# Choosing tokens in a two-layer transformer kernel: where the rows' moments are taken, how many places normalised rows have, and how the biases are loaded

## The chip, the cores and the metric

The kernel runs on one core of a Trainium2 chip. The metric is the device time of one execution in microseconds; the time before is the median of three runs. All engines of the core (TensorE = PE, VectorE = DVE, ScalarE = ACT, GpSimd = POOL, SyncE = SP, which here issues nearly all DMAs) run their own instruction lists and meet at semaphores.

## The reference

The input x is [16, 256, 128] in f32: 16 batches of 256 rows of 128 channels, 4096 rows or 32 tiles of 128 rows. Four residual blocks follow one another:

```
x = x + layernorm(attn0(layernorm(x)))   # 16 heads, three attentions mixed by a gate
x = x + layernorm(ffn0(layernorm(x)))    # 32 experts, each chooses 8 rows of a batch
x = x + layernorm(attn1(layernorm(x)))   # 8 heads on latent keys and values
x = x + layernorm(ffn1(layernorm(x)))    # 8 experts, each row chooses 2, and a shared one
```

The change lies in ffn0 and, for the moments, in attn0. What ffn0 computes:

```
logits = x @ gate_w.T + gate_b             # [16, 256, 32]
probs  = softmax(logits, axis=rows)        # over the 256 rows of a batch
vals, idx = top_k(probs over rows, 8)      # 8 rows for each of 32 experts
merged = sum_k vals[k] * x[idx[k]]         # [16, 32, 128]
h = gelu([merged, 1] @ w1)                 # per expert [129, 512]
o = [h, 1] @ w2                            # per expert [513, 128]
out[idx[k]] += vals[k] * o
```

Here x is the layer-normalised input: each row needs its mean and its variance (its moments) and (variance + eps) to the power -0.5.

## The kernel before

The kernel is a row of phases, each with its own lists for the engines, with a barrier of all engines between them: a front, `phase_attend0` (attn0), `phase_ffn0` (ffn0), `phase_attend1` and `phase_moe`. The residual stream `resid` stays in SBUF as 32 tiles [128 rows, 128 channels], two for each batch.

**phase_attend0** goes in turns, one for each batch, each with 24 slots (`SLOTS`). A turn attends for batch b, projects for batch b+1 and finishes batch b-1. Its order is written out by hand: `PLAN` says in which slot which task runs, and each engine goes through the same slots in its own list. A unit of attention (24 in a turn) passes through scores on PE, maximum on DVE (L965), exponential on ACT (L1084), normalisation on POOL (L831, a slot later), transposes on PE (L1216, three slots later) and values. Scores have two PSUM banks, so scores of unit u wait until the maximum of unit u-2 has been taken. In slot 16 (`ADD_Y`) DVE runs `add_y(b-1)`: it normalises the output y (L925) and adds it to `resid` (L930). The moments of y and POOL's two instructions on them (L855, L857) come some slots earlier. The last turn attends and follows, but no longer projects; a drain finishes batch 15.

**phase_ffn0** chooses tokens in four quads (`QUADS`) of four batches, 8 tiles each. For a quad: `moments(q)` on DVE (L1452, L1456), two instructions on POOL (L1405, L1407), `normalize(q)` on DVE (L1466) into `xn[:, q % 2]`, `turned(q)` on PE (transposes, L1623) with two copies on ACT (L1555), `scored(q)` on PE (L1631), then on DVE logits (L1476) and maximum (L1478), the exponential on ACT (L1561), and on DVE (L1482 to L1490) the sum's reciprocal, the probabilities, their eight largest and their removal, which gives `pick`. `picked(q)` (L1640) transposes the picks, ACT copies them (L1569), and `gathered(q)` (L1646 to L1650, recorded at L1615) multiplies the normalised rows with them; ACT stores the result in `merged` (L1564, L1571). `keep_streaming(n)` (L1652) issues n matmuls of 128x512 whose result nothing reads; each stands as two in the profile. `xn` has two places, so `normalize(2)` waits for the gathering of quad 0. All matmuls made by the helper `mm` stand at L1615.

Beside it SP loads weights from the start: `w1` and `w2` of each step of four experts, 1 MiB each, five or six slots ahead. After three steps' weights it waits for POOL, which clears `w1b`, `w2b` and `merged` after quad 0's instructions (L1409 to L1411), and then loads the biases with 8 DMAs of 16 partitions each: rows 16 to 31 of each 32 stay zero. The expert loop (`STEPS0` = 8) is `hidden`, bias on DVE (L1495), Gelu on ACT (L1576), `transposed` (L1687), copy on DVE (L1503), `output`, bias on DVE (L1507), store by SP (L1367). `o` has two places: step n's addition waits for the store of step n-2. `w1` of step n+6 is loaded after `hidden(n)`, `w2` of step n+5 after `output(n)`; these and the stores share SP's one queue.

## Time and profile before

| what | us |
|---|---|
| median of 3 runs (1699.53 to 1707.07) | 1704.97 |
| the profiled execution | 1713.84 |
| its span in the trace | 1711.7 |
| PE busy | 1589.4 (93%) |
| DVE busy | 1227.4 (72%) |
| ACT busy | 1056.1 (62%) |
| POOL busy | 818.6 (48%) |

The span is what the trace covers; the execution's own time is 2.1 us longer. The first attention ends at 1098.9 us, ffn0's instructions start at 1100.5 us. The page cuts the span into 40 slices of 42.8 us; a digit is the busy share in tenths, and `PEclk` the granted clock of TensorE in tenths of full speed:

```profile
PE   6699999999999999999999999788399997999997
PEclk9899999999999999999999999988579999999999
GB/s 168 146 69 73 50 66 75 51 63 74 55 63 70 58 63 70 57 65 69 60 61 71 60 63 52 95 233 194 1 2 2 2 3 1 1 13 7 13 7 13
```

The 26th to 28th slices hold ffn0: PE less busy, a lower clock, and the only stretch with much DMA. A line of the timeline gives the start, the duration from the first to the last of the instructions merged in it, engine, source line, operation, what it writes and reads, and how many; in brackets the idle time of the engine before it and who ended that. A line of the windows gives busy time and instruction count of each engine.

### The profile page before, as it was taken

Reading aid. Unit: us, or ns where it says so; the run is one execution under the profiler, and the core shown is the slowest. Engines: PE = TensorE matmul, PEld = TensorE weight load, DVE = VectorE, ACT = ScalarE, POOL = GpSimd, SP = SyncE. Lnnn points to the kernel's source line nnn. Section 1 sums busy time; section 2 is a strip of 40 time slices with the busy share of each in tenths; the row PEclk is TensorE's granted clock in tenths of the full one; section 3 lists DMA queues with packets and bytes.
Section 4 is the critical chain, followed back from the end, with each engine's and each line's share of the span. In section 5 each row is a group of like instructions: output and inputs, shape, how many; then the busy total and the mean of one; then the engine's idle time right before and its main releaser. Section 6 shows DMA issues by size and latency. Waiting matters only on the chain. (4 is left out here: it accounts for less than half of the span.)

```text
span 1711.7 us, 36446 instructions
## 1 busy us (share of the span) xinstructions
PE 1589.4 (93%) x11306; PEld 1095.5 (64%) x11306; DVE 1227.4 (72%) x5067; ACT 1056.1 (62%) x3708; POOL 818.6 (48%) x921
## 2 busy tenths in 40 slices
PE   6699999999999999999999999788399997999997
PEld 4466766676766766766766766445277775566664
DVE  6577788787787788778778777554457875566765
ACT  2277777787787777777777777421667775323331
POOL 2555555556556555556656655411636675100101
PEclk9899999999999999999999999988579999999999
DMA  5523223223222222222222222285000000000000
GB/s 168 146 69 73 50 66 75 51 63 74 55 63 70 58 63 70 57 65 69 60 61 71 60 63 52 95 233 194 1 2 2 2 3 1 1 13 7 13 7 13
DMA packets 77840, 100.96 MB, mean 59 GB/s; under 512 B 27177, under 2 KB 35922, under 8 KB 77202
## 3 DMA queue, kind: packets, MB, share of 16 engines
q1 hardware_dynamic: 77266, 98.11, 21.7%
q8 instruction: 93, 1.52, 0.4%
q14 instruction: 97, 0.79, 0.2%
q10 hardware_dynamic: 384, 0.52, 0.1%
HBM read 33.03 MB, written 6.82 MB: 23 GB/s over the span
## 5 line engine op out<-in xcount | busy, mean ns | idle before, releaser
L1084 ACT ACTIVATE at_p<-at_p,at_nm 128x256 f32<-128x256 f32 (+1 forms) x1024 | 455.7, 448 | 207.1 <-DVE at_nm L965 207.1
L831 POOL TENSOR_TENSOR at_p<-at_p,at_rz 128x512 f32<-128x512 f32 x384 | 399.6, 1042 | 355.4 <-DVE at_rz L972 351.3
L1124 PE MATMUL at_psS<-at_kk,at_qT 128*128 128x512 f32 (+1 forms) x1024 | 403.5, 496 | 3.8 <-DVE at_kk L898 3.2
L965 DVE CUSTOM_DVE_ANT_0 at_p<-at_psS,at_e_mask 128x256 f32<-128x256 f32 (+1 forms) x1024 | 312.6, 352 | 96.1 <-PE at_psS L1124 95.4
L1216 PEld LDWEIGHTS at_psT<-main_ident,at_p 128*128 128x128 f32 x1536 | 186.9, 141 | 98.8 <-issue 55.1
L1216 PE MATMUL at_psT<-main_ident,at_p 128*128 128x128 f32 x1536 | 232.8, 274 | 9.1 <-ACT l_pT L729 7.1
L1084 ACT ACTIVATION_READ_ACCUMULATOR at_p<-at_p,at_nm 128x1 f32 x1024 | 194.9, 190 | 0.0
L1124 PEld LDWEIGHTS at_psS<-at_kk,at_qT 128*128 128x128 f32 x1024 | 164.9, 191 | 28.6 <-issue 14.8
L2232 ACT ACTIVATE moe_s<-moe_ps,moe_e_b 128x512 f32<-128x512 f32 x80 | 55.0, 687 | 164.5 <-PE moe_ps L2392 164.4
L2392 PE MATMUL moe_ps<-main_xT_all,moe_e_w 128*128 128x512 f32 x320 | 151.8, 606 | 0.0
L1124 PE MATMUL at_psM<-at_nqT,l_w_q 96*128 96x256 f32 x512 | 131.8, 386 | 3.7 <-ACT at_kst L1033 3.0
L1124 PEld LDWEIGHTS at_psM<-at_nqT,l_w_q 96*128 96x128 f32 x512 | 97.6, 193 | 50.4 <-issue 35.9
L1867 POOL TENSOR_TENSOR at_p<-at_p,at_rz 128x512 f32<-128x512 f32 (+3 forms) x128 | 89.4, 724 | 79.0 <-DVE at_rz L1955 79.0
L1987 ACT ACTIVATE at_p<-at_psS,at_nm 128x32 f32<-128x32 f32 (+7 forms) x256 | 94.5, 388 | 29.9 <-DVE at_nm L1928 27.3
L1124 PE MATMUL at_psM<-at_xT,at_e_w_k 128*128 128x256 f32 x384 | 99.5, 390 | 6.3 <-DVE at_xT L956 5.7
L728 DVE COPY l_pT<-at_psT 128x512 f32<-128x512 f32 x128 | 87.8, 686 | 21.1 <-PE at_psT L1216 21.1
L851 POOL TENSOR_TENSOR at_qst<-at_rc,at_rsn 128x512 f32<-128x512 f32 x64 | 81.4, 1272 | 44.7 <-DVE at_rsn L890 44.6
L1124 PE MATMUL at_psO<-l_pT,l_val 128*32 128x256 f32 (+1 forms) x2048 | 96.5, 329 | 0.0
L2392 PEld LDWEIGHTS moe_psY<-moe_e_w,moe_hT 128*128 128x128 f32 x512 | 66.9, 194 | 37.2 <-issue 23.0
L851 POOL TENSOR_TENSOR at_kst<-at_rc,at_rsn 128x512 f32<-128x512 f32 x64 | 81.6, 1275 | 18.5 <-DVE at_rsn L890 18.5
L2392 PEld LDWEIGHTS moe_ps<-main_xT_all,moe_e_w 128*128 128x128 f32 x320 | 56.8, 194 | 48.5 <-issue 44.9
L2200 POOL TENSOR_TENSOR moe_var<-moe_mv,moe_eps 128x4 f32<-128x4 f32 x8 | 1.6, 200 | 177.7 <-DVE moe_mv L2317 177.7
(315 smaller groups left out, 3035.9 us busy)
## 6 DMA issues: line engine op xcount, KB each, us to landing
at_qT<-at_qst SPq DMA_DIRECT2D x504, 64.0 KB, 2.0
at_kk<-at_kst SPq DMA_DIRECT2D x384, 64.0 KB, 2.0
ffn_w<-w SPq DMA_DIRECT2D x16, 1024.0 KB, 10.7
ks_dram<-l_pT SPq DMA_DIRECT2D x12, 256.0 KB, 4.1
at_ksb<-ks_dram SPq DMA_DIRECT2D x16, 192.0 KB, 2.7
main_resid<-x SPq DMA_DIRECT2D x8, 256.0 KB, 4.6
out<-moe_out SPq DMA_DIRECT2D x8, 256.0 KB, 2.0
moe_e_w<-m_w SPq DMA_DIRECT2D x3, 640.0 KB
```

The source lines that it names most:

```text
L728: return copy(pT[:, k % 2, j0, :, 128:384], bank.rearrange("p (a x) -> p a x", a=2))
L831: nc.gpsimd.tensor_tensor(pv, pv, rz[:, r, 0:n_].unsqueeze(2).to_broadcast([128, n_, 512 // n_]), ALU.mult).then_inc(norm_ready, 1)
L851: nc.gpsimd.tensor_tensor(dst, rc[:, turn % 2, :].rearrange("p (a t) -> p a t", a=2), rsn[:, turn % 2, :].rearrange("p (a t) -> p a t", a= ...
L965: nc.vector.tensor_tensor_reduce(p[:, s % P_RING, w * i:w * i + w], psS[:, s % 2, w * i:w * i + w], mask[:, 256 - w:256], -1.0, FLT_MAX, A ...
L1084: last = nc.scalar.activation(seg, seg, ACT.Exp, bias=nm[:, r, i:i + 1], scale=-1.0, accum_out=z[:, r, i:i + 1])
L1124: return nc.tensor.matmul(out, lhsT, rhs, start=start, stop=stop, skip_group_check=True)
L1216: last = nc.tensor.transpose(psT[:, u % 2, 128 * i:128 * i + 128], p[:, r, 128 * i:128 * i + 128], ident[:])
L1867: last = nc.gpsimd.tensor_tensor(pv, pv, rz[:, r, i::2].unsqueeze(2).to_broadcast([128, 2, at.stop - at.start]), ALU.mult)
L1987: last = nc.scalar.activation(p[:, r, h, to], psS[:, 2 * (s % 2) + h, at], ACT.Exp, bias=nm[:, r, 2 * h + i:2 * h + i + 1], accum_out=z[:, ...
L2200: nc.gpsimd.tensor_tensor(var[:], mv[:, :, 1], eps[:], ALU.add).then_inc(s_var, 1)
L2232: nc.scalar.activation(s1[:, n % 2, :], ps1[:, n % 2, :], ACT.Silu, bias=b1[:, n:n + 1]).then_inc(s_silu, 1)
L2392: return nc.tensor.matmul(out, lhsT, rhs, start=start, stop=stop, skip_group_check=True)
```

## The change

- In the first attention's turns, after `add_y` has updated the two tiles of batch b (0 to 14), DVE takes their moments (`row_moments`), and POOL turns the variances into factors in slot 17. They are kept in `row_mv` and `row_rstd` until ffn0, where only the last batch's moments are still taken.
- Normalised rows get a third place, in the buffer of `hT`, which the choice doesn't use: quads 0, 1, 2 are normalised, turned and scored ahead of the loop, quad 3 in it.
- The biases come as whole arrays [128, 8, ...] with their zero rows: two DMAs, no clearing and no wait for it.
- The filler matmuls go from 7 and 3 calls to 3 at the start, and from 3, 3, 2 to 2, 2, 2 in the loop. ACT's exponential now waits for the picks of the quad before (they share a buffer).

```diff
@@ phase_attend0, POOL
+                        if s == t.ADD_Y + 1 and t.mode in ("body", "last"):
+                            of_rows = slice(2 * t.b - 2, 2 * t.b)
+                            pool.wait_ge(row_mv_ready, t.b)
+                            nc.gpsimd.tensor_tensor(row_var[:, of_rows], row_mv[:, of_rows, 1], eps[:, 0:2], ALU.add).then_inc(row_var_ready, 1)
+                            pool.wait_ge(row_var_ready, t.b)
+                            nc.gpsimd.tensor_tensor(row_rstd[:, of_rows], row_var[:, of_rows], halfneg[:, 0:2], ALU.pow).then_inc(row_rstd_ready, 1)
@@ phase_attend0, DVE, end of add_y
+                    if b < B - 1:
+                        row_moments(b)
+                def row_moments(b):
+                    dve.wait_ge(row_mv_ready, b)
+                    for i in range(2):
+                        last = nc.vector.bn_stats(row_stats[:, i, :], resid[:, 2 * b + i, :])
+                    last.then_inc(row_stats_ready, 1)
+                    dve.wait_ge(row_stats_ready, b + 1)
+                    for i in range(2):
+                        last = nc.vector.bn_aggr(row_mv[:, 2 * b + i, :], row_stats[:, i, :])
+                    last.then_inc(row_mv_ready, 1)
@@ phase_ffn0, SP
-                        sp.wait_ge(bias_zero, 1)
                         for dst, src in ((w1b, "w1_bias"), (w2b, "w2_bias")):
-                            for j in range(4):
-                                sp.dma_start(dst[32 * j:32 * j + B], io[src][B * j:B * j + B]).then_inc(rows_loaded, 16)
+                            sp.dma_start(dst[:], io[src]).then_inc(rows_loaded, 16)
@@ phase_ffn0, POOL
-                for q in range(QUADS):
...
-                    if q == 0:
-                        nc.gpsimd.memset(w1b[:], 0.0)
-                        nc.gpsimd.memset(w2b[:], 0.0).then_inc(bias_zero, 1)
-                        nc.gpsimd.memset(merged[:], 0.0).then_inc(merged_zero, 1)
+                pool.wait_ge(s_mv, 1)
+                nc.gpsimd.tensor_tensor(var[:, NT - 2:], mv[:, NT - 2:, 1], eps[:, 0:2], ALU.add).then_inc(s_var, 1)
+                pool.wait_ge(s_var, 1)
+                nc.gpsimd.tensor_tensor(rstd[:, NT - 2:], var[:, NT - 2:], halfneg[:, 0:2], ALU.pow).then_inc(s_rstd, 1)
+                nc.gpsimd.memset(merged[:], 0.0).then_inc(merged_zero, 1)
@@ phase_ffn0, DVE
-                moments(0)
                 normalize(0)
+                normalize(1)
+                moments_of_last_batch()
+                normalize(2)
                 for q in range(QUADS):
-                    if q + 1 < QUADS:
-                        moments(q + 1)
...
-                    if q + 1 < QUADS:
-                        normalize(q + 1)
+                    if q == 2:
+                        normalize(3)
@@ phase_ffn0, ACT
                 turned(0)
-                act.wait_ge(merged_zero, 1)
+                turned(1)
                 for q in range(QUADS):
                     act.wait_ge(s_nmax, q + 1)
+                    if q:
+                        act.wait_ge(s_pick, q)
...
-                    if q + 1 < QUADS:
-                        turned(q + 1)
+                    if q in (0, 2):
+                        turned(2 + q // 2)
@@ phase_ffn0, PE
-                keep_streaming(7)
-                turned(0)
-                scored(0)
                 keep_streaming(3)
+                for q in range(3):
+                    turned(q)
+                    scored(q)
                 for q in range(QUADS):
-                    if q + 1 < QUADS:
-                        turned(q + 1)
+                    if q == 2:
+                        turned(3)
                     picked(q)
-                    if q + 1 < QUADS:
-                        scored(q + 1)
+                    if q == 2:
+                        scored(3)
                     gathered(q)
                     if q + 1 < QUADS:
-                        keep_streaming(3 if q + 2 < QUADS else 2)
+                        keep_streaming(2)
```

## Rows read from the trace of the kernel before

**Rows 1.** Windows, first attention: span, busy us of PE, PEld, DVE, ACT, POOL, clock, DMA, GB/s.

```profile
140.00:1075.00 935.00, 924.49 (x6395) 641.85 (x6397) 741.14 (x3190) 709.23 (x2615) 544.59 (x529) 1.00 0.26 63
```

**Rows 2.** Timeline of a middle turn: start us, us, engine, line, what, [idle before].

```profile
638.96 0.08 DVE L965 DVE_READ_ACCUMULATOR2_ANT at_nm<- 128x1 f32 x1
...
641.08 1.13 PE L1124 MATMUL at_psS<-at_kk,at_qT 128*128 128x512 f32 x2
...
642.24 0.42 DVE L965 CUSTOM_DVE_ANT_0 at_p<-at_psS,at_e_mask 128x256 f32<-128x256 f32 x1 [1.27 <-PE at_psS L1124]
```

**Rows 3.** Timeline of the last turn, same place.

```profile
1075.73 0.30 PEld L1124 LDWEIGHTS at_psS<-at_kk,at_qT 128*128 128x128 f32 x2 [0.20 <-DVE at_nm L965]
```

**Rows 4.** Timeline, end of the first attention: moments and normalisation of y.

```profile
1096.01 0.48 DVE L912 BATCH_NORM_STATS2 at_ystats<-at_psM 128x6 f32<-128x128 f32 x2
...
1096.53 0.25 DVE L917 BATCH_NORM_AGGREGATE at_ymv<-at_ystats 128x2 f32<-128x6 f32 x2
...
1097.87 0.60 DVE L925 TENSOR_SCALAR at_yn<-at_y,at_ymv,at_yrstd 128x128 f32<-128x128 f32 x2 [1.09 <-POOL at_yrstd L857]
```

**Rows 5.** Timeline, start of the choice.

```profile
1100.54 9.06 PE L1615 MATMUL ffn_bank<-main_xT_all,main_ident 128*128 128x512 f32 x14 [4.90 <-PEq L2487]
...
1104.87 3.51 POOL L1409 MEMSET ffn_w1b<- 128x4096 f32 x1
...
1104.96 6.51 DVE L1466 TENSOR_SCALAR ffn_xn<-main_resid,ffn_mv,ffn_rstd 128x128 f32<-128x128 f32 x8 [2.11 <-POOL ffn_rstd L1407]
...
1111.52 1.09 PE L1623 MATMUL ffn_bank<-main_ident,ffn_xn 128*128 128x128 f32 x8 [1.93 <-DVE ffn_xn L1466]
...
1113.34 1.08 PE L1631 MATMUL ffn_bank<-ffn_xTq,cho_e_gate_w 128*32 128x256 f32 x8 [0.73 <-ACT ffn_xTq L1555]
```

**Rows 6.** Timeline, second quad of the choice.

```profile
1115.74 2.14 DVE L1466 TENSOR_SCALAR ffn_xn<-main_resid,ffn_mv,ffn_rstd 128x128 f32<-128x128 f32 x8 [0.30 <-POOL ffn_rstd L1407]
...
1120.21 0.64 PE L1631 MATMUL ffn_bank<-ffn_xTq,cho_e_gate_w 128*32 128x256 f32 x8
...
1120.78 1.97 PE L1615 MATMUL ffn_bank<-ffn_h,ffn_xn 128*128 128x32 f32 x16
...
1122.58 2.82 PE L1615 MATMUL ffn_bank<-main_xT_all,main_ident 128*128 128x512 f32 x6
```

**Rows 7.** Timeline, last quad of the choice and first expert matmuls.

```profile
1137.78 3.62 PE L1615 MATMUL ffn_bank<-ffn_h,ffn_xn 128*128 128x32 f32 x16
...
1137.90 0.48 DVE L1476 TENSOR_SCALAR ffn_h<-ffn_bank,cho_e_gate_b 128x256 f32<-128x256 f32 x1 [1.50 <-PE ffn_bank L1631]
...
1141.08 0.43 DVE L1490 TENSOR_TENSOR ffn_pick<-ffn_h 128x256 f32<-128x256 f32 x1
...
1144.27 0.38 PE L1640 MATMUL ffn_bank<-main_ident,ffn_pick 128*128 128x128 f32 x2
...
1145.12 1.97 PE L1615 MATMUL ffn_bank<-ffn_h,ffn_xn 128*128 128x32 f32 x16 [0.46 <-ACT ffn_h L1569]
...
1147.55 3.40 PE L1615 MATMUL ffn_bank<-ffn_w,ffn_merged 128*32 128x512 f32 x16 [0.46 <-ACT ffn_merged L1571]
```

**Rows 8.** Windows, choice and expert loop, columns as in rows 1.

```profile
1101.00:1118.40 17.40, 14.74 (x40) 6.22 (x40) 14.02 (x52) 1.67 (x4) 9.06 (x7) 0.75 1.01 367
...
1118.40:1131.00 12.60, 10.21 (x74) 6.79 (x73) 11.05 (x54) 3.76 (x9) 2.36 (x4) 1.00 1.00 124
...
1149.50:1166.20 16.70, 12.67 (x188) 7.03 (x180) 7.02 (x12) 2.99 (x5) 0.00 (x0) 0.97 0.88 308
...
1107.00:1110.00 3.00, 2.60 (x7) 0.81 (x5) 3.00 (x4) 0.00 (x0) 3.00 (x3) 1.00 1.05 388
...
1113.00:1116.00 3.00, 2.66 (x10) 1.04 (x11) 1.84 (x13) 0.76 (x3) 1.84 (x2) 0.51 1.05 386
```

**Rows 9.** Timeline, expert loop, step 3.

```profile
1163.02 1.08 PE L1615 MATMUL ffn_bank<-ffn_w,ffn_hT 128*32 128x128 f32 x32 [0.83 <-issue]
...
1166.23 0.29 DVE L1507 TENSOR_TENSOR ffn_o<-ffn_bank,ffn_w2b 128x128 f32<-128x128 f32 x1 [3.30 <-DMA o_dram<-ffn_o]
```

More of the change, by code:

```diff
@@ L674, in phase_attend0 @@
         yn = ph.sb("yn", [128, 2, C])
+        row_stats = ph.sb("row_stats", [128, 2, 6])
         psS = ph.ps("psS", [128, 2, 512])
@@ L701, in phase_attend0 @@
             "ystats_ready", "ymv_ready", "yvar_ready", "yrstd_ready", "yn_ready", "resid_ready"))
+        row_stats_ready, row_mv_ready, row_var_ready, row_rstd_ready = (S("row_" + n) for n in ("stats", "mv", "var", "rstd"))
+        row_mv, row_var, row_rstd = g["row_mv"], g["row_var"], g["row_rstd"]
         Q_DMAS, K_DMAS = 16, 12
@@ L1622, in turned @@
                         for i in range(4):
-                            last = nc.tensor.transpose(tokens(k)[:, 128 * i:128 * i + 128], xn[:, q % 2, 4 * k + i, :], ident[:])
+                            last = nc.tensor.transpose(tokens(k)[:, 128 * i:128 * i + 128], normal_rows(q)[:, 4 * k + i, :], ident[:])
                         last.then_inc(s_psT, 1)
@@ L2553, in lay_out @@
         of_group = rows.reshape(STEPS0, 4, 1, -1).transpose(1, 2, 0, 3)
-        a[name] = c(np.broadcast_to(of_group, (4, B) + of_group.shape[2:])).reshape(4 * B, STEPS0, -1)
+        of_rows = np.zeros((4, GROUP0) + of_group.shape[2:], np.float32)
+        of_rows[:, 0:B] = of_group
+        a[name] = of_rows.reshape(4 * GROUP0, STEPS0, -1)
     a["wq1T"] = c(i["L1_attn_wq"].reshape(C, 8, HD1).transpose(2, 1, 0))
```

44 lines of the change are left out of this document (21 added, 23 removed).

## The prediction

> **What bounds the kernel now.** I read the page's first two parts, then the busy time in windows, then the timeline of three places. In the first attention (everything up to 1098 us) TensorE is the bound: from 140 to 1075 us it is busy 924.49 of 935 us at the full clock (1.00), while DVE has 741.14 and POOL 544.59 [rows 1]. The reader is to see that small extra work on DVE or POOL is free there wherever TensorE does not wait for it.
>
> The stage of the change starts at 1100.5 us. There TensorE is at no bound: it runs filler matmuls and waits for chains through DVE, POOL and ACT. I measure the choice by T0, the start of the first expert matmul, now 1147.55 [rows 7]. It spans 47.0 us. The expert loop behind it is partly paced by DMA: the output addition of step 3 sat 3.30 us until a store landed, and starts at 1166.23 [rows 9]. The profiled execution took 1713.84 us (span 1711.7), 8.9 us or 0.5% over the median 1704.97. I work out a difference in the former and take it from the latter.
>
> **Moments in the attention's turns.** 15 batches (0 to 14) get two bn_stats and two bn_aggr on DVE. The same four, on y, run from 1096.01 to 1096.78: 0.77 us [rows 4]. That is 11.6 us of DVE. POOL gets an addition and a power; the identical pair made DVE wait 1.09 us [rows 4], so 16.4 us of POOL. On the path each lies between 0 and its whole, 28 us together. I look at who waits: the turn at 637 us has the new work right after the addition to the residual. Behind it, DVE's masked maximum of unit 16 is read out at 638.96, and TensorE starts the scores of unit 18, which need it, only at 641.08: 2.0 us of room against 0.77. DVE then idles 1.27 us before 642.24 and so has caught up [rows 2]. POOL's pair stands in slot 17 behind a rotation, and comes after DVE's moments in time, since its normalisation in that slot already waits for DVE's slot 17; POOL idles 390 of 935 us [rows 1]. In the last turn there are no projections to cover it: at 1075.73 TensorE's weight load already waited 0.20 us for this same maximum [rows 3]. I charge 0.8 us once, and nothing in the other 14. If the cover were gone, each turn would cost 0.8 to 1.9.
>
> **Start of the choice.** Now: DVE takes moments(0), waits 2.11 us for POOL's power, and from 1104.96 the 8 normalisations took 6.51 us, because POOL cleared the bias buffers beside them; elsewhere the same 8 take 2.14 [rows 5, 6]. TensorE transposes quad 0 at 1111.52 [rows 5]. After: normalisation can start at 1100.5 and is done at 1102.7, quad 1 at 1104.9. TensorE is held by its own filler, though: 3 calls, that is 6 matmuls at 0.86 us each. (0.86: 14 of them took 9.06 us with the first ones at half clock [rows 5], against 0.47 for 6 in 2.82 at full clock [rows 6]; twice 0.43.) So the first transposes start at 1100.5 + 5.2 = 1105.7, 5.8 us earlier. DVE has the last batch's moments (0.8) and quad 2 behind it (2.14, plus up to 1.1 for POOL's one remaining clearing): done by 1109.
>
> **Three quads at once.** Transposes to scores of one quad are 1.82 us start to start (1111.52 to 1113.34 [rows 5]), scores 0.64 at full clock [rows 6]: 2.5 per quad. Three give 1113.2. DVE's chain from logits to picks is 1137.90 to 1141.51 = 3.6 us [rows 7]; quad 0's starts at 1109.0, so picks are ready at 1112.7, before TensorE wants them.
>
> **The loop.** Picks transposed to gathering starts 0.85 (1144.27 to 1145.12), gathering to filler 1.8 (1120.78 to 1122.58), 4 filler matmuls 1.9: 4.55 per quad [rows 6, 7]. DVE's 3.6 fits within, and its waits change hands: ACT's exponential of quad 1 now stands behind the copy of quad 0's turned picks, 1114.05, which still gives picks at 1116.8 for 1117.75. So picked(0) 1113.2, picked(1) 1117.75, then turned(3) at 1122.3, picked(2) 1123.4, scores(3), gathering(2) 1124.75, filler until 1128.45. DVE's last chain starts at 1124.8 and ends at 1128.4, level with it. picked(3) at 1128.45, and from there to T0 as now, 1144.27 to 1147.55 = 3.3 [rows 7]: T0 = 1131.7. The choice gains 15.8 us.
>
> **Bias loads.** Removed: POOL's clearings (3.51 us the larger [rows 5]) and 8 DMAs of 16 partitions, 1.31 MB; SP's queue no longer waits for POOL. Added: 2 DMAs over 128 partitions, 2.62 MB. The first six weight loads (1.05 MB each, from their shapes) were through at 1118.4; the biases then moved at 124 GB/s for 12.6 us [rows 8]. Full-width loads move at 388 [rows 8]. The bounds of the new ones are these two rates, 6.8 us and 21 us; I take 6.8, as the new DMAs have the shape of the weight loads. The Trainium skill (SBUF — State Buffer, Door 1: The DMA port swizzle) says that bandwidth goes by how many of 16 ports the partitions reach; 16 neighbouring ones reach 4. By it, an estimate of a quarter of 435 = 109 GB/s goes with the 124 seen, and 128 rows get the full rate.
>
> **Where the loads then bind.** After: biases done 1125.2, five loads at 2.7 us each to 1138.7, the last five (w1(6), w2(5), w1(7), w2(6), w2(7)) to 1152.2, if issued in time, which they are (T0 + 13 = 1145 for the last). Now the same five, 1149.5 to 1166.2, moved 308 x 16.7 = 5.1 MB, and step 3's addition went exactly at their end [rows 8, 9], since the store that it waits for shares their queue. So step 3 comes at 1152.2, not when TensorE has its output ready, which now is at 1164.1 = T0 + 16.6 [rows 9] and would be 1148.3. The gain that reaches the end is 1166.23 - 1152.2 = 14.0, and 3.9 us of TensorE's earliness is lost to DMA. That also covers up to 3.9 us of errors above. From there I take all as now.
>
> **Sum.** -14.0 + 0.8 = -13.2 us: 1700.6 for the profiled execution, 1691.8 for the median. I forecast 1692, with 1686 to 1698 as its own range: the three runs spread over 7.5 us, and the loads may let through 2 us more or less.
>
> **Rivals.**
> *The clock falls in the choice.* The granted clock was 1.00 in 1107 to 1110 and 0.51 in 1113 to 1116, after a stretch of 3 us in which TensorE had little but 1.09 us of transposes [rows 5, 8]. The change takes 7 filler calls to 3 at the start and 3 to 2 in the loop, and puts three quads of transposes and narrow scores in a row. At half clock gathering is 3.62 for 1.97, 4 filler matmuls 3.4 for 1.9, scores 1.08 for 0.64 [rows 5 to 7], transposes at most 1.1 more. Only in the three quads: 4.6 us, nearly all inside the 3.9 of cover. All through: 4.6 + 3 x 3.1 + 1.5 + 1.65 = 17 us, T0 = 1148.7, gain gone: 1706. Against it: the loop keeps TensorE some 80% busy with fillers, and with that 1118.4 to 1131 had 1.00 [rows 8]. Half of it would give 1698.
> The Trainium skill (TensorE: Matmul & The Clock Gate, Part 4: PE-mode transpose) says that transposes do not count as activity for the full clock; this speaks for that rival, and the fall at 1113 agrees.
>
> *The biases stay slow.* At 124 GB/s they end at 1139.5, the five last loads at 1166.5, and the first bias addition waits 6 us. Step 3 then comes where it is now: 1706. It needs the width not to matter.
>
> *The attention pays* (the other side). If slot 16's maximum and POOL's next normalisation are late in every turn, the bill is 15 x (0.77 + 1.09) = 27.9 us, less 14.0: 1718.9. It decides from 0.94 us per turn. For it: TensorE shows next to no idle time, so that each delay beyond its room is paid in full; against it stands the room of 2.0 us.
>
> *The loads never bind*, if the store lands ahead of the later weights: gain 1166.23 - 1148.3 = 17.9, time 1687.9.
>
> *The change does nothing here*: only if the old first chain had been hidden, which its idle times exclude.
>
> **Chances.** Forecast 0.60 (faster 0.57, same 0.03). Clock 0.16 (0.05, 0.10, 0.01). Slow biases 0.06 (same 0.05, slower 0.01). Attention 0.06 (same 0.03, slower 0.03). Loads never bind 0.10 (faster). Nothing 0.02 (same). Together faster by over 0.5% 0.72, within 0.5% 0.23, slower 0.05; 0.5% (8.5 us) is what a measurement of this kernel can tell from no change. The range 1684 to 1704 leaves out the worst of the clock, slow biases and attention.
>
> **What would show it.** First quad transposed about 5.2 us after the stage's start; the exponential of quad 0 some 9.5 us after it; T0 31 us after it; DMA at 388 GB/s without a dip from 1102 to 1138; step 3's addition behind a DMA wait near 51.7 us after the start; granted clock 1.00 from 6 us on. The first attention ends under 1 us later. I am wrong if it ends more than 3 us later, if the clock is 0.5 over more than 8 us of the choice, or if the expert loop takes back more than 4 us.

## Result and the profile after

The kernel after took 1696.20 us in the median of 20 runs (1690.86 to 1700.11), the kernel before 1707.31 us beside it (20 runs, 1699.53 to 1711.87). The ratio is 0.9933, with a 95% interval from 0.9923 to 0.9943: 11.1 us less. Forecast were 13.2 us less and 1692 us, with a range from 1684 to 1704. The sign, the place and the time lie inside the forecast; the saving is 2 us smaller and its make-up is in part another, as shown below.

The profiled execution of after took 1693.05 us. The first two parts of its page, cut to what is read:

```profile
span 1690.9 us, 36430 instructions
...
PE 1572.1 (93%) x11288; PEld 1085.8 (64%) x11288; DVE 1224.4 (72%) x5067; ACT 1054.8 (62%) x3708; POOL 818.2 (48%) x943
...
PEclk9799999999999999999999999989589999999999
```

POOL has 943 instructions, 921 in before. The page alone shows little else: no engine's share tells of an edit that shortens a chain of waits. So I cut both kernels' timelines at the same nine marks. The stage of the choice starts at S, 1100.50 us before and 1102.54 after; T0 is the start of the first expert matmul. I took a second profile of each kernel, unchanged, and it turned out to be needed:

| stretch (us) | before | before, second profile | after | after, second profile |
|---|---|---|---|---|
| start to the first addition to the residual | 193.38 | 193.37 | 195.15 | 193.61 |
| from there to the last turn's addition | 881.02 | 880.92 | 881.00 | 880.93 |
| from there to S | 26.10 | 26.10 | 26.39 | 26.39 |
| S to T0 | 47.05 | 44.39 | 32.44 | 32.44 |
| T0 to step 3's output addition | 18.68 | 18.02 | 18.83 | 18.83 |
| from there to the eight products | 14.21 | 14.01 | 14.45 | 14.25 |
| the products | 8.41 | 5.36 | 5.55 | 5.70 |
| from there to the second attention | 40.77 | 40.26 | 39.09 | 38.94 |
| second attention | 214.90 | 214.74 | 211.87 | 212.73 |
| experts behind it | 267.18 | 267.23 | 266.13 | 267.58 |
| span | 1711.7 | 1704.4 | 1690.9 | 1691.4 |

The first pair of profiles differs by 20.8 us, the second by 13.0 us, the medians by 11.1 us. Of the 7.8 us by which the first pair differs more, 7.3 lie between the two profiles of before, which are one program.

**The choice.** The next fence is the timeline of after from S to the first expert steps (start in us, us, engine, line, operation, tiles and shapes, count, and in brackets the idle time ahead and what ended it). It answers [rows 5 to 7] and [rows 9].

```profile
1102.58 5.46 PE L1636 MATMUL ffn_bank<-main_xT_all,main_ident 128*128 128x512 f32 x6 [4.93 <-PEq L2508]
1102.58 4.20 DVE L1484 TENSOR_SCALAR ffn_xn<-main_resid,main_row_mv,main_row_rstd 128x128 f32<-128x128 f32 x16 [1.64 <-PEq L2508]
...
1107.37 2.63 DVE L1484 TENSOR_SCALAR ffn_hT<-main_resid,main_row_mv,main_row_rstd 128x128 f32<-128x128 f32 x8
...
1107.83 1.14 PE L1644 MATMUL ffn_bank<-main_ident,ffn_xn 128*128 128x128 f32 x8
...
1110.26 1.09 PE L1644 MATMUL ffn_bank<-main_ident,ffn_xn 128*128 128x128 f32 x8
...
1112.65 1.09 PE L1644 MATMUL ffn_bank<-main_ident,ffn_hT 128*128 128x128 f32 x8
...
1115.94 1.97 PE L1636 MATMUL ffn_bank<-ffn_h,ffn_xn 128*128 128x32 f32 x16 [0.46 <-ACT ffn_h L1590]
1117.75 3.27 PE L1636 MATMUL ffn_bank<-main_xT_all,main_ident 128*128 128x512 f32 x4
...
1123.71 1.96 PE L1636 MATMUL ffn_bank<-main_xT_all,main_ident 128*128 128x512 f32 x4
...
1131.64 0.44 PE L1661 MATMUL ffn_bank<-main_ident,ffn_pick 128*128 128x128 f32 x2
...
1134.98 3.35 PE L1636 MATMUL ffn_bank<-ffn_w,ffn_merged 128*32 128x512 f32 x16 [0.47 <-ACT ffn_merged L1592]
...
1148.30 0.29 DVE L1525 TENSOR_TENSOR ffn_o<-ffn_bank,ffn_w2b 128x128 f32<-128x128 f32 x1 [1.44 <-DMA o_dram<-ffn_o]
...
1153.81 0.29 DVE L1525 TENSOR_TENSOR ffn_o<-ffn_bank,ffn_w2b 128x128 f32<-128x128 f32 x1 [3.50 <-DMA o_dram<-ffn_o]
...
```

The reader is to see four things. DVE normalises the 16 tiles of two quads in 4.20 us at the very start, with no moments and no power in front of them. The transposes of the three quads follow one another 2.4 us apart from 1107.83, 5.3 us behind S, right behind the filler. The filler at 1117.75 took 3.27 us, where the same four at 1123.71 took 1.96: the clock had fallen 16 us behind S. And step 3's output addition waits 3.50 us for a store, as it did before [rows 9].

**The attention.** The same place of a middle turn as in [rows 2]:

```profile
639.87 0.49 DVE L948 BATCH_NORM_STATS2 at_row_stats<-main_resid 128x6 f32<-128x128 f32 x2
640.39 0.25 DVE L952 BATCH_NORM_AGGREGATE main_row_mv<-at_row_stats 128x2 f32<-128x6 f32 x2
...
642.84 1.12 PE L1146 MATMUL at_psS<-at_kk,at_qT 128*128 128x512 f32 x2
644.00 0.42 DVE L987 CUSTOM_DVE_ANT_0 at_p<-at_psS,at_e_mask 128x256 f32<-128x256 f32 x1 [0.62 <-PE at_psS L1146]
644.36 0.71 POOL L866 TENSOR_TENSOR main_row_rstd<-main_row_var,at_halfneg 128x2 f32<-128x2 f32 x1
```

DVE's idle time ahead of the masked maximum fell from 1.27 us to 0.62: the 0.7 us of new work came out of DVE's slack. TensorE's scores of unit 18 start at 642.84 for 641.08, and these 1.76 us are the later start of this whole execution (the first addition came at 195.15 for 193.38), so they came no later in the turn. From the first turn's addition to the last turn's the kernel took as long as before, within 0.1 us.

**The transfers.** Windows of both kernels at the time of the bias loads (span, busy us of PE, PEld, DVE, ACT, POOL with counts, granted clock, DMA share, GB/s); first after, then the second profile of before:

```profile
1111.00:1121.00 10.00, 8.09 (x51) 4.66 (x50) 7.42 (x25) 3.85 (x10) 0.00 (x0) 0.86 1.07 397
1121.00:1131.00 10.00, 9.03 (x60) 6.28 (x59) 4.38 (x15) 3.58 (x10) 0.00 (x0) 0.97 1.01 403
1131.00:1141.00 10.00, 8.17 (x76) 4.36 (x78) 2.64 (x5) 3.23 (x5) 1.80 (x1) 0.83 1.05 386
1141.00:1151.00 10.00, 7.46 (x128) 4.46 (x123) 4.92 (x9) 1.79 (x3) 0.00 (x0) 1.00 1.05 389
```

```profile
1111.00:1121.00 10.00, 8.51 (x32) 4.15 (x32) 8.69 (x41) 2.42 (x6) 1.84 (x2) 0.66 1.17 338
1121.00:1131.00 10.00, 8.71 (x63) 5.88 (x63) 8.54 (x46) 3.14 (x8) 2.10 (x4) 1.00 0.91 130
```

After has no dip; before falls to 130 GB/s for the ten microseconds of its narrow bias loads, at a DMA share of 0.91: the engines were occupied and moved little.

### The profile page after: what moved, and what is told of

Same layout as the page of the kernel before. It is cut to its first block and busy times, and to the rows that moved or that the text cites. A ratio compares the mean times of both kernels' runs of the same rounds, so it can differ in the third digit from the quotient of the medians.

```text
span 1690.9 us, 36430 instructions
## 1 busy us (share of the span) xinstructions
PE 1572.1 (93%) x11288; PEld 1085.8 (64%) x11288; DVE 1224.4 (72%) x5067; ACT 1054.8 (62%) x3708; POOL 818.2 (48%) x943
## 5 line engine op out<-in xcount | busy, mean ns | idle before, releaser
L854 POOL TENSOR_TENSOR at_qst<-at_rc,at_rsn 128x512 f32<-128x512 f32 x64 | 81.3, 1270 | 43.5 <-DVE at_rsn L899 43.4
```

The source lines that it names most:

```text
L854: nc.gpsimd.tensor_tensor(dst, rc[:, turn % 2, :].rearrange("p (a t) -> p a t", a=2), rsn[:, turn % 2, :].rearrange("p (a t) -> p a t", a= ...
```

## The experiments

The theory going in was the prediction's own: start of the choice and loop save time up to T0, the biases take 6.8 us of DMA, and step 3's store is what binds behind T0. Rivals: another bound behind T0, the clock, the biases' width. Twelve experiments ran, beside runs of before. Ratios are to before, with 95% intervals; kernels that ran at different times are compared through before. An interval of 0.002 either way is 3.4 us, so differences of a few us between two kernels are often not clear of noise, and a mark in a single profile holds for that execution.

### The same kernel again

No edit.

> The changed kernel once more, as the measure beside the next three. All times in these expectations count from the start of ffn0's instructions. In the first look T0 (first expert matmul) came at 32.4 us, step 3's output addition at 51.3, the end of the expert loop at 65.7, and the eight products after it took 5.6 us at the full clock where the kernel before took 8.4 at half. Theory: the first three are fixed by the program and repeat within 1.5 us; the last is the clock's luck and may be 8.4 here. Rival: the 2.9 us are part of the change and repeat. Ratio 0.993 expected.

Measured: 1695.66 us, ratio 0.992 (0.99 to 0.9941); T0 at S + 32.44 and step 3 at S + 51.27, both as in the first profile. T0 came at S + 32.4 in the two experiments on six output places below as well, which leave the choice as it is: after's choice repeats.

### Before again

No edit of before; a second profile, and what two equal kernels read as.

> The kernel before once more, for a second profile. The two spans of before and changed kernel differ by 20.8 us, the medians by 11. Times count from the start of ffn0's instructions. Theory (T0 and step 3 are the program's, the rest is where TensorE's clock falls and rises, which differs between executions): T0 at 47.05 and step 3's addition at 65.7 within 1 us; the stretches products (8.4), spread to the next phase (40.8) and second attention (214.9) may each come out 1 to 3 us shorter. Rival: the first profile is typical, all repeats within 1 us, and the 20.8 us are real while the timed runs lose them elsewhere.

Measured: ratio 0.9991 (0.998 to 1.0002), span 1704.4 us against 1711.7. T0 is at S + 44.39, not 47.05. The timeline says why:

```profile
1137.65 1.97 PE L1615 MATMUL ffn_bank<-ffn_h,ffn_xn 128*128 128x32 f32 x16
1139.45 1.96 PE L1615 MATMUL ffn_bank<-main_xT_all,main_ident 128*128 128x512 f32 x4
...
1144.78 1.92 PE L1615 MATMUL ffn_bank<-ffn_w,ffn_merged 128*32 128x512 f32 x16 [0.47 <-ACT ffn_merged L1571]
```

The gathering of quad 2 took 1.97 us here and 3.62 in the execution that I predicted from [rows 7]: that one was at half clock from 37 to 43 us behind S, this one at full clock from 19 to 63. The products behind the expert loop were at half clock there (8.41 us) and not here (5.36). So 2.7 us of the choice and 3.1 us of the products, which the first profile of before holds, belong to one execution and not to the program: I had expected T0 to repeat within 1 us. A third execution of the same choice, in the experiment with four output places, had T0 at S + 46.05 and half clock from 39 to 42 us. Before's T0 is thus a spread of 44.4 to 47.1, and what a part of the change saves up to T0 is uncertain by as much.

### The biases as before, the rest as after

```diff
-    sp.dma_start(dst[:], io[src]).then_inc(rows_loaded, 16)
+    for j in range(4):
+        sp.dma_start(dst[32 * j:32 * j + B], io[src][B * j:B * j + B]).then_inc(rows_loaded, 16)
```

with SP's wait for the clearing ahead of it, and POOL's two clearings behind the last batch's factors.

> The changed kernel, but the biases loaded as before: cleared on POOL (after the last batch's factors), then 8 DMAs of 16 partitions. Theory (narrow DMAs run at 124 GB/s, and the loop is paced by loads): 1.31 MB take some 12 us instead of 6.8 for 2.62, SP waits 1 to 3 us for POOL, so the last load ends 6 to 8 us later; T0 within 1 us of 32.4 but for 2 us more where the clearing blocks DVE's third normalisation; step 3's addition at 57 to 59 instead of 51.3; time 5 to 7 us over the changed kernel, ratio 0.997. Rival (the bias loads are hidden): step 3 stays within 1.5 us of 51.3 and the time is that of the changed kernel.

Measured: 1701.85 us, 0.9947 (0.9931 to 0.9963), some 6 us more than after beside it. T0 came at S + 38.73, which the theory missed: it had T0 at 31.4 to 35.4. Step 3 came at S + 56.56, half a microsecond ahead of what it had. The timeline shows two causes for the late T0, neither of them the width of a load:

```profile
1105.65 5.90 DVE L1488 TENSOR_SCALAR ffn_hT<-main_resid,main_row_mv,main_row_rstd 128x128 f32<-128x128 f32 x8
...
1118.32 3.76 PE L1640 MATMUL ffn_bank<-main_xT_all,main_ident 128*128 128x512 f32 x4
...
1122.96 3.63 PE L1640 MATMUL ffn_bank<-ffn_h,ffn_xn 128*128 128x32 f32 x16 [0.46 <-ACT ffn_h L1594]
```

DVE's third normalisation took 5.90 us beside POOL's clearings, against 2.63 in after; and the clock was 0.50 from 16 to 29 us behind S, so that fillers and the gathering took nearly twice their time. In after it was low for 3 us at that place. Of the 6.3 us the hold makes 1.4: quad 0's gathering starts at S + 14.8 for 13.4. The other 4.9 are clock. That the clearing brought the clock down is not shown: the next experiment clears nothing and has nearly the same stretch of half clock.

The Trainium skill (SBUF — State Buffer, Who interferes with whom) says that a DVE instruction in a two-port mode and a GpSimd instruction shut each other out for the whole instruction. 5.90 us against 2.63 for the same eight operations agrees, and so does the 6.51 of [rows 5] against 2.54 in the kernel "Only the bias part of the change", which is before without this clearing.

### Narrow bias loads of the new bytes

```diff
-    sp.dma_start(dst[:], io[src]).then_inc(rows_loaded, 16)
+    for j in range(8):
+        sp.dma_start(dst[16 * j:16 * j + 16], io[src][16 * j:16 * j + 16]).then_inc(rows_loaded, 16)
```

The same 2.62 MB in sixteen loads of 16 partitions; no clearing, no wait.

> The changed kernel with the same 2.62 MB of biases, not cleared, but in 16 DMAs of 16 partitions each instead of 2 of 128. Theory (a load into 16 partitions moves at about 124 GB/s): the biases take 21 us instead of 6.8, the last load ends 14 us later, T0 stays within 2 us of 32.4 and step 3's addition comes at 62 to 66 instead of 51.3; time 11 to 14 us over the changed kernel, about that of the kernel before. Rival (only the rows' small total was slow, or several such DMAs go side by side): 388 GB/s, step 3 within 3 us of 51.3.

Measured: 1707.42 us, 1.0004 (0.9986 to 1.0021). The width alone takes the whole gain. Window and timeline of this kernel:

```profile
1120.00:1141.00 21.00, 19.07 (x97) 12.06 (x95) 5.72 (x19) 5.60 (x13) 1.78 (x1) 0.75 1.03 159
...
1143.94 1.30 DVE L1514 TENSOR_TENSOR ffn_bank<-ffn_bank,ffn_w1b 128x512 f32<-128x512 f32 x2 [7.71 <-DMA ffn_w2b<-w_bias]
...
1162.81 0.29 DVE L1526 TENSOR_TENSOR ffn_o<-ffn_bank,ffn_w2b 128x128 f32<-128x128 f32 x1 [6.94 <-DMA o_dram<-ffn_o]
1168.32 0.29 DVE L1526 TENSOR_TENSOR ffn_o<-ffn_bank,ffn_w2b 128x128 f32<-128x128 f32 x1 [4.02 <-DMA o_dram<-ffn_o]
```

159 GB/s over 21 us, 7.71 us of DVE waiting for the biases, then 6.94 at step 2 and 4.02 at step 3 for a store. Step 3 came at S + 64.78, where I expected 62 to 66. T0 came at S + 36.10, outside the 2 us around 32.4 that I expected: the clock was 0.50 from 13 to 27 us behind S, with no clearing in the kernel, and why is open. The rival "the biases stay slow" of the prediction was priced at 1706 and needs exactly this condition, which after does not have: it moved 397 to 403 GB/s there.

The prediction cites the Trainium skill (SBUF — State Buffer, Door 1: The DMA port swizzle) for the rule that the partitions reached set the rate; 159 GB/s for 16 neighbouring partitions against 397 for 128, with the same bytes, and 130 in before agree with the rule, and lie above the estimate of 109 made from it. The windows also hold wide loads at their edges, so these rates are upper bounds of the narrow ones; from 1124 to 1126 us, in the middle of the narrow loads, it was 131.

### Only the bias part of the change

Before, with the two wide loads; no clearing, no wait of SP for it.

```diff
-    sp.wait_ge(bias_zero, 1)
...
-    for j in range(4):
-        sp.dma_start(dst[32 * j:32 * j + B], io[src][B * j:B * j + B]).then_inc(rows_loaded, 16)
+    sp.dma_start(dst[:], io[src]).then_inc(rows_loaded, 16)
```

> The kernel before with only the biases loaded whole, with their zero rows, and not cleared. Theory (in the old order the choice ends after the loads): DVE's first eight normalisations take 2.1 to 3.2 us instead of 6.5, so T0 comes at 43 to 44.5 instead of 47.05, the loads are through before it, and the loop follows with its store wait at step 3 no longer than 3.3 us: 2.5 to 4.5 us faster than before, ratio 0.998. Rival (clearing was hidden by the filler matmuls): T0 moves by less than 1 us, ratio 1.000.

Measured: 1704.30 us, 0.9974 (0.9957 to 0.9992), T0 at S + 40.92: 3.5 us earlier than in before's second profile. I had expected 43 to 44.5, that is 2.5 to 4 us less than the 47.05 of the first profile; the saving of 3.5 is within that, and only the base did not repeat. Step 3 at S + 58.96, T0 + 18.0.

### Only the moments in the attention

Before, with the new moments, powers and `moments_of_last_batch`, two places and old biases.

```diff
+                    if b < B - 1:
+                        row_moments(b)
...
-                moments(0)
                 normalize(0)
+                moments_of_last_batch()
...
-                    if q + 1 < QUADS:
-                        moments(q + 1)
```

> The kernel before with the moments and POOL's factors taken in the first attention's turns (15 batches), the last batch's in ffn0 after the first normalisation; two places, old order, old fillers, old biases. Theory: nothing in the turns (the last addition to the residual of the last turn comes 881.0 us after the first one, as before) and 0.3 us at the attention's end; in the choice the 8.8 us ahead of the first transposes become the 9.1 of the filler calls (gain 2), and each later quad loses 2.3 us of moments from DVE and its wait for POOL's power (gain 0.9 to 1.2 each): T0 at 41 to 43.5, time 2 to 6 us under before, ratio 0.998. Rival (DVE and POOL have no room in the turns): 15 x 0.8 to 1.9 us longer attention, ratio 1.004 or more.

Measured: 1707.92 us, 0.9976 (0.9964 to 0.9987), T0 at S + 39.74, 4.7 us earlier than in before's second profile (expected 41 to 43.5, again from 47.05, so 3.6 to 6.1 less). From the first addition to the last turn's it took 880.98 us, and 26.39 from there to S, against 880.92 and 26.10 in before's second profile. That is the attention's bill by itself: 0.3 us, once, at the end.

### Both parts, still two places

The two edits above together, on before's loop and fillers.

> The moments' part and the biases' part together on the kernel before, so the changed kernel without the third place, the new order of the quads and the fewer fillers. Times count from the start of ffn0's instructions. T0 was 44.4 (second look of the kernel before), 39.7 with the moments alone, 40.9 with the biases alone, 32.4 with all. Theory (the parts add up, each takes its own stretch out of the same chain): T0 at 35.5 to 37, step 3's addition at 52.5 to 54, time 6 to 9.5 us under before, ratio 0.9955; the third place and the order are then worth 3.5 to 4.5 us of T0 and 2 to 4 us of time. Rival (the two parts remove the same wait, the normalisation that the clearing holds up): T0 at 38 to 40, ratio 0.997, and the third place's part is the larger one.

Measured: 1701.93 us, 0.9973 (0.9958 to 0.9989); T0 at S + 37.31, step 3 at S + 56.19 (T0 + 18.9). The theory's 0.9955 lies outside the interval and its T0 of 35.5 to 37 just short of the measured one; the rival's 0.997 lies inside, though its T0 of 38 to 40 missed. The rival said that both parts remove the same wait, and the transposes of quad 0 show that they do; in this order before's second profile (S = 1100.39), the biases alone (S = 1102.17) and the moments alone (S = 1102.31):

```profile
1111.79 1.24 PE L1623 MATMUL ffn_bank<-main_ident,ffn_xn 128*128 128x128 f32 x8 [2.46 <-DVE ffn_xn L1466]
```

```profile
1110.99 1.04 PE L1619 MATMUL ffn_bank<-main_ident,ffn_xn 128*128 128x128 f32 x8
```

```profile
1110.95 1.04 PE L1639 MATMUL ffn_bank<-main_ident,ffn_xn 128*128 128x128 f32 x8
```

In before they wait 2.46 us for the normalisation that the clearing held and come at S + 11.4. With either part they follow the filler at S + 8.8 and 8.6: without the clearing nothing holds the normalisation, and without the moments it is over before the clearing starts. So the sum 3.47 + 4.65 = 8.1 counts some 2.6 us twice, and 5.5 is left. From S the two together save 7.1, but S itself came 1.66 us later behind the last turn's addition than in before (27.76 for 26.10), with the clock at 0.50 from 10 to 7 us ahead of S; from that addition they save 5.4.

In time the biases alone bring 4.4 us, the moments alone 4.1 and both 4.6, each within 2 to 3 us, which agrees with the shared term but does not show it by itself. From both parts to after, with the third place, the new order and the shorter fillers, T0 goes from 37.31 to 32.44 and the ratio from 0.9973 to 0.9933: 6.8 us, within 3 either way, and the largest of the pieces.

### The old fillers, the rest as after

Seven filler calls at the start for three, and 3, 3, 2 behind the first three quads of the loop for 2, 2, 2.

```diff
-                keep_streaming(3)
+                keep_streaming(7)
...
-                        keep_streaming(2)
+                        keep_streaming(3 if q + 2 < QUADS else 2)
```

> The changed kernel with the old number of filler calls: 7 at the start, 3, 3, 2 in the loop. Theory (3.9 us of the choice's gain are lost to the loads anyway): T0 comes at 36 to 38 instead of 32.4, but step 3's addition stays within 2 us of 51.3, and the time within 2 us of the changed kernel's. Rival (the choice's end sets the end): step 3 moves by as much as T0, 4 us or more, ratio 0.995.

Measured: 1698.47 us, 0.9944 (0.9924 to 0.9964). T0 is 6.8 us later than after's (S + 39.21), and step 3 comes at S + 56.56, T0 + 17.35. I had expected T0 at 36 to 38 and step 3 within 2 us of 51.3, because I thought that the loads bind it: wrong. When T0 is late, the loads that were issued ahead of it are through (12 GB/s from 1140 to 1143), the last ones start only as TensorE frees their buffers, and step 3 follows TensorE, with 0.7 us of its store's wait on top. Of 5.3 us at step 3 the median shows about 2, which is not clear of noise.

This kernel says one thing more. It has the third place and the new order, and the same fillers as the kernel with both parts and two places; its T0 of 39.21 is not earlier than that one's 37.31, both from single profiles. What T0 gains in the last piece thus comes only with the shorter fillers. Shorter fillers on two places were not run, so whether the third place is needed for them is open.

### No filler in the loop

```diff
-                    if q + 1 < QUADS:
-                        keep_streaming(2)
```

> The changed kernel without the filler matmuls between the quads (2, 2, 2 calls removed; the 3 at the start stay). Theory: without them the granted clock falls to 0.5 in the loop, gathering takes 3.6 instead of 1.97 us, but four fillers of 1.9 to 3.3 us go as well, so T0 comes at 30 to 33 us; and since step 3 is paced by the loads, it stays at 51 to 53 either way and the time moves by less than 2 us. Rival (fillers earn their place): T0 later than 35 and the time 3 us or more over the changed kernel. Second rival (fillers only cost): clock stays 1.00, T0 at 28, step 3 still near 51.

Measured: 1697.81 us, 0.9919 (0.9902 to 0.9936), against 0.992 for after beside it: no difference. The clock was 0.50 from 16 to 35 us behind S, where after's was low for two stretches of 3 us; T0 came at S + 33.02. The remaining fillers of the loop save no time and cost none: what their matmuls took is what the half clock took without them. The rival of the falling clock is true in its mechanism: without these fillers the clock falls for 20 us, and T0 comes 0.6 us later.

### Six places for the expert output

```diff
-        o = ph.sb("o", [128, 2, C])
+        o = ph.sb("o", [128, 6, C])
...
-                    if n >= 2:
-                        dve.wait_ge(o_stored[n % 2], 16 * (n // 2))
+                    if n >= 6:
+                        dve.wait_ge(o_stored[n - 6], 16)
```

Each step has its own semaphore; nothing else changes. Eight places, one for each step, don't fit in SBUF: an array that comes later in the phase needs 768 bytes of each partition, and 560 would be left.

> The changed kernel with six places for the expert loop's outputs instead of two (a semaphore for each store), so that no addition waits for a store until step 6. Times count from the start of ffn0's instructions. Theory (the store of step 1 shares SP's queue with the weight loads, and step 3 waits for it until the last five loads are through at 51.3 us): the 3.5 us wait goes, step 3's addition comes at 48 to 49.3, the clock does not fall behind it (steps 4 and 5 now take 3.1 and 4.7 us instead of 3.45), the loop ends at 60 to 61.5 instead of 65.6: 4 to 5 us faster than the changed kernel, ratio to before 0.990. Rival (the loads themselves are the pace): the wait moves to the weights on TensorE or to the store of step 0 at step 6, and the loop ends as late as now, ratio 0.9925.

Measured: 1687.40 us (1686.90 to 1688.32), 0.9881 (0.9857 to 0.9905). That is 8.9 us less than after by the ratios, 0.9933 - 0.9881 of 1707, within some 4 us either way, and more than the 4 to 5 that I expected. The output additions, which in after waited for a store:

```profile
1151.01 0.29 DVE L1525 TENSOR_TENSOR ffn_o<-ffn_bank,ffn_w2b 128x128 f32<-128x128 f32 x1 [1.24 <-PE ffn_bank L1636]
1154.46 0.29 DVE L1525 TENSOR_TENSOR ffn_o<-ffn_bank,ffn_w2b 128x128 f32<-128x128 f32 x1 [1.24 <-PE ffn_bank L1636]
```

Both wait for TensorE alone, and the first seven additions stand 3.44 to 3.50 us apart. Step 3 comes at S + 49.08 = T0 + 16.65, the 16.6 that the prediction had without a wait. So not one weight was late: what bound step 3 in after was the store in the same queue as the loads, and only because the next output had no other place. The loop ends 3.0 us earlier (62.51 against 65.52; I had expected 60 to 61.5), and the fall of the clock at 53 to 57 us behind S, which follows the wait of 3.50 us in after, is gone. The second attention took 208.52 us against 212.73 and 211.87. Its windows, from its start to its end, say what of it is shorter; in this order the second profile of before, after, six places:

```profile
1222.43:1437.17 214.74, 196.90 (x2432) 156.96 (x2432) 146.09 (x564) 142.60 (x625) 129.89 (x187) 0.92 0.01 2
```

```profile
1212.90:1424.77 211.87, 193.78 (x2432) 154.64 (x2432) 146.08 (x564) 142.04 (x625) 129.67 (x188) 0.94 0.01 2
```

```profile
1209.12:1417.64 208.52, 189.79 (x2432) 151.54 (x2432) 146.08 (x564) 142.06 (x625) 129.66 (x187) 0.97 0.01 2
```

The same 2432 matmuls, the same DVE time, and a mean clock of 0.92, 0.94 and 0.97. The phase begins at half clock in every kernel. Twice what the granted clock lacks to 1.00, added up over windows of 2 us, gives the time at half clock in the phase: 34 us in before, 25 in after and 14 with six places; TensorE is busy 3.1 and 4.0 us less from one to the next, and the phase 2.9 and 3.4 us shorter. A phase that no edit touches is thus shorter by the clock alone. All fourteen profiles line up by this figure: the five with 34 or 35 us (before twice, the moments only, the old biases, the filler behind the products) took 214.7 to 215.5 us, the three with 28 or 29 (before's four places, no loop filler, after's second profile) 212.1 to 212.7, the five with 24 or 25 (the others) 211.3 to 211.9, and the one with 14 took 208.5. That the change or the six places set this figure is not shown: after's two profiles had 25 and 29, and the narrow biases, whose second attention starts at S + 122 as in before's second profile, had 24.

### Four places in before

The same with four places, on the kernel before.

> The kernel before with four places for the expert loop's outputs instead of two (a semaphore for each store; more do not fit), which takes the 3.3 us wait at step 3 away. Theory (the wait and the fall of the clock behind it cost the kernel before as much as the changed one, where six places gave 8.8 us): step 3's addition at 63.7 instead of 65.7, no fall of the clock in steps 4 and 5, loop end at 76 to 77.5 instead of 79.9, time 3 to 9 us under before, ratio 0.997; the change is then worth 12 to 16 us between the two kernels without the wait (1687.4 against about 1701). Rival (the wait was the changed kernel's own bill from its earlier start): gain here below 1.5 us, so that without the wait the change is worth 19.

Measured: 1704.64 us, 0.9972 (0.9957 to 0.9987), so 4.8 us less than before. Step 3 waits for TensorE alone and comes at S + 62.66 = T0 + 16.61, and the clock does not fall behind it. In this profile 2.3 us of the gain stand in the second attention (212.47 us, mean clock 0.93). Without the wait in either kernel the change is worth 0.9881 / 0.9972 = 0.9909, that is 15.6 us; with it, 11.1. The intervals of the two ratios leave some 5 us either way on this difference of 4.5, so that the store takes a part of the change's gain is likely and not shown. The two kernels have different numbers of places, but neither trace shows a wait for one.

### The clock held up in the products

Six places, and two filler calls behind the transposes of pairs 1 to 5 after the expert loop.

```diff
                 for n in range(PAIRS):
                     rows_turned(n)
+                    if 1 <= n <= 5:
+                        pe.wait_ge(s_turned, n)
+                        for _ in range(2):
+                            mm(spread_bank(n - 1), ident[:], g["xT_all"][:, 0:512])
```

> The changed kernel with six output places, and with two filler calls (2 x 2 matmuls' worth as the profile counts them) after the transposes of pairs 1 to 5 at the end of ffn0, where the granted clock is 0.5 from 81 us after the phase's start until 24 to 30 us into the second attention. Theory (more matmuls in that stretch bring the clock back before the second attention starts): 1.00 from about 95 us on, the second attention takes 203 to 207 us instead of 208.5 to 212.7, time 2 to 5 us under the kernel with six places alone (0.9881), ratio about 0.986. Rival (the stretch's chain through ACT and POOL is held up by the fillers): the next phase starts 1 to 3 us later, the clock falls again before it, ratio 0.989 or more.

Measured: 1691.94 us, 0.9880 (0.9866 to 0.9895), as without the filler; the theory's 0.986 and its shorter second attention missed. In the one profile the clock stayed at 1.00 from 91 to 107 us behind S, and then fell at 108, as the next phase began. A low stretch of 34 us stands in both kernels: in the one with six places from 80 to 114, here from 108 to 142, so that it lay wholly in the second attention, whose windows read:

```profile
1209.50:1424.35 214.85, 197.02 (x2432) 157.01 (x2432) 146.07 (x564) 142.48 (x625) 129.86 (x187) 0.92 0.01 2
```

214.85 us for 208.52, with 7.2 us more of TensorE in the same matmuls. The ratios are equal, so these 6.3 us between two single profiles are not a difference of the kernels' medians.

## Why the prediction was right, and where it was not

**Attention: right in kind, too dear by half a microsecond.** 0.8 us once was forecast, 0.3 measured, in both profiles of after and with the moments alone. In two later profiles with these moments (two places, narrow biases) the clock fell once ahead of S and the stretch took 1.7 us more than in before; whether the moments bring that about is open. The argument that DVE's and POOL's work hides in the turns' slack is shown by 881.0 us in all four profiles and by DVE's idle time, which fell from 1.27 to 0.62 us. The rival "the attention pays" at 1718.9 had its price from 0.77 + 1.09 us in every turn, and no turn paid.

**Start of the choice: right.** Transposes at S + 5.2 forecast, S + 5.3 measured, right behind the filler that was forecast to hold them.

**T0: 1.2 us late.** S + 31.2 forecast, S + 32.44 measured, twice. The difference is the filler of 3.27 us for 1.96, at half clock. The forecast asked for full clock from 6 us on; it was low at 16 to 19 and at 33 to 36. The fall at 16 us stands in both profiles of after, some 4.5 us behind the third quad's transposes, in the first filler of the loop. The Trainium skill (TensorE: Matmul & The Clock Gate, Part 4: PE-mode transpose) says that a transpose does not count as busy for the full clock the way another matmul does; a fall soon after three quads of them agrees, and does not single them out. The clock also fell in before, at 12 us, which turns one quad at a time, so the third quad is not shown to be the cause. It did not last, and the rival "the clock falls in the choice", with 17 us, took place in one term of its many.

**The failed step: what the choice gains.** The prediction subtracted T0 = 1131.7 from the 1147.55 of one execution [rows 7] and had 15.8 us. Both ends were off: after's by the 1.2 us above, and before's by 2.7 us, since that execution ran the gathering ahead of its last at half clock, which stands in the very row from which I took 3.62 us as the rival's price. Second profile against second profile the choice gains 11.95 us, against the third execution of before's choice 13.6. This is the term that was mis-sized. It could have been seen ahead of the result: one row of gathering at 3.62 beside rows at 1.97 says that the base may not be typical.

**Biases: right.** Wide at 388 GB/s forecast, 397 to 403 measured; as narrow loads the same bytes cost 12 us.

**Step 3: right in time, wrong in its reason's reach.** S + 51.7 forecast, S + 51.27 measured in two profiles, with a wait of 3.50 us for the store. The loads ran as forecast, at 386 to 403 GB/s without a dip from 1111 to 1151. What the store costs was less: I had the output ready at T0 + 16.6 and 3.9 us lost, and with six places it is ready at T0 + 16.65, so that T0 + 18.83 loses 2.2. Of the difference, 1.2 is T0's own lateness, which the loads covered. "The loads bind" was the store and not the weights. And the "cover of 3.9 us for errors above" is true only where T0 is early: with the old fillers step 3 went with T0.

**From there "all as now": nearly.** Behind step 3 the second profiles differ by +0.24 and +0.34 in the loop and the products, -1.32 up to the second attention, -2.01 in it and +0.35 behind it: -2.4 us together, where the forecast had nothing. The 2.0 in the second attention are clock, as the windows above show, and not shown to be the change's; the forecast did not look at the clock behind the stage at all. With the 0.3 of the attention, -11.95 and +0.81 up to step 3, and +0.24 in the front this makes the 13.0 us of these two spans; the medians' 11.1 are 2 us less, within what single executions differ by.

So the forecast of -13.2 came near in part by luck, through errors of unlike sign: step 3 was to gain 14.0 us and gained 11.14 against the second profile (the choice 3.9 us less, and 1.0 us less of it lost on the way to step 3), the attention was charged 0.5 us too much, and 2.4 us behind step 3 were not in it. The start, the width of the loads and the store as what step 3 waits for were right by their own mechanism.

**What stays open.** Why the clock falls at 66 to 81 us behind S in some kernels (products in 8.4 us) and not in others (5.4): it goes with no one edit here, and before shows both. What in the stage ahead decides how long the second attention stays at half clock: it goes neither with the marks nor with one edit (24 us with the narrow biases, 34 with the old ones, 14 with six places), and after's two profiles differ by 0.9 us at equal marks. Why the clock is low for 14 us early in the choice with the old and the narrow biases, and for 3 in after. And what the third place is worth without the shorter fillers.

## What to carry to other kernels

Before you subtract from a single profile, look in it for equal operations of unequal length: a gathering of 3.62 us beside one of 1.97 says that a stretch ran at half clock, and the marks behind it are then not the program's but the execution's; take a second profile or use the rows at the other level. When a shortened chain runs into a wait for a store, ask what the store waits behind and whether its buffer needs to be reused at all: here four more places of 512 bytes per partition brought 8.9 us beside the change's 11.1 (six places on after: 1687.4 us, 0.9881 of before), though part of it is the clock behind. When two parts are tried one at a time, ask whether they remove the same wait: here either one took the first quad's 2.6 us. Clearing a buffer on POOL is not free because POOL is: beside it DVE took 5.90 us for 2.63.

## What was not expected of the hardware

- One program shows its clock differently from execution to execution, at the same point: before at 0.50 from 37 to 43 us behind S in one and at 1.00 in the other, with T0 at 47.05 and 44.39. After's T0 repeated within 0.05 us in four executions.
- A short wait costs clock as well: in both profiles of after the clock was 0.50 for 3 us from 53 us behind S, behind DVE's 3.50 us wait for the store at 51, and not in the kernel with six places.
- The second attention of 2432 equal matmuls took from 208.5 to 215.5 us in fourteen profiles, by its clock alone (mean 0.97 to 0.92).
- Filler that holds the clock in one phase can put off the fall to the next: 91 to 107 us held, 108 to 142 low, in one profile.
- A wide load of a whole buffer, zero rows and all, is faster than narrow loads of half the bytes: at the rates of the windows 2.62 MB at 397 GB/s are 6.6 us, and 1.31 MB at 124 are 10.6 [rows 8].
